# Tree products of one batch element dealt out anew between ScalarE and VectorE, inside the next element's work

### What is the reference?

```python
h = h + _L1_ffn_ref(...)      # f1: attention, then eight gated experts
h = h + _L2_attn_ref(...)     # a2: attention
h = h + _L2_ffn_ref(...)      # f2: a tree of 255 nodes, depth 7
...
# inside _L2_ffn_ref
for _ in range(DEPTH + 1):
    score = einsum('td,td->t', flat_x, w1s[current]) + b1s[current]
    choice = ((sign(score) + 1.0) / 2.0).astype(int32)
    current = current * 2 + choice + 1
path_weights = gelu(abs(logits), approximate=False)
for i in range(DEPTH + 1):
    t_i = einsum('td,tdo->to', flat_x, w2s[nodes_i]) + b2s[nodes_i]
    out = out + t_i * path_weights[:, i][:, None]
```

### What was edited?

The table of spots and the list of spots that VectorE takes are rewritten, so that VectorE takes 17 of 48 units. At `f1_lead`, `f1_rt` and `f2_path` ScalarE takes the first units ahead of its next instruction of the layer and the last two behind it; at `f1_rows` and `a2_rows` its single unit stands behind the evacuation. `f2_end` is gone; `f2_turned` (2) and `a2_probs` (3, inside the loop over the score tiles) are new. The 48 units, their matmuls and their additions stay.

```diff
@@ -863,7 +863,7 @@
                 yield at((5.3, 7.2)[s])
                 high(s)
             if side:
-                side(act, "f1_lead")
+                side(act, "f1_lead", 0, 3)
             for s in range(nt):
                 for n, later in zip(STACK_OF[0], (1.1, 3.2, 5.2)):
                     yield at(FIRST + STEP * s + later)
@@ -878,6 +878,8 @@
                         act.wait_ge(chan(f"{tag}_stack{i}", None).full, len(STACK_OF[i]) * (batch[0] * nt + s + 1))
                     high(s + 2)
             act.drain().then_inc(S(f"{tag}_stacked"), 1)
+            if side:
+                side(act, "f1_lead", 3)
 
         def dve_stack(dve, tag, nt, at):
 
@@ -1007,13 +1009,15 @@
             for i in range(3):
                 sp.dma_start(Q6[96 + i:97 + i, 0:NH * ne, :], MR[NH * ne * i:NH * ne * (i + 1), :]).then_inc(S(f"{tag}_mplaced"), 16)
 
-        def attend_act(act, tag, ne, at):
+        def attend_act(act, tag, ne, at, side=None):
             yield at(MAXIMA + 1)
             M = chan(f"{tag}_mrows", None)
             ps, w = M.get()
             act.wait_ge(M.full, w)
             act.activation(MR[0:3 * NH * ne, :].rearrange("p (c n) -> p c n", c=2), ps[0:3 * NH * ne, :, 0:CH],
                            ACT.Identity).then_inc(S(f"{tag}_mrow"), 1)
+            if side:
+                side(act, "f1_rows")
             SB = chan(f"{tag}_scoreT", None)
             ku = 0
             for e in range(ne):
@@ -1753,9 +1757,9 @@
             dve.drain()
 
         UNITS2 = 8 * T
-        SPOTS = dict(f1_n=2, f1_lead=5, f1_max=4, f1_rows=2, f1_place=2, f1_probs=2, f1_n2=3, f1_rt=5, f1_w96=4,
-                     a2_n=2, a2_parts=6, a2_rows=1, f2_n=3, f2_path=6, f2_end=1)
-        BY_DVE = ("f1_place", "f1_probs")
+        SPOTS = dict(f1_n=2, f1_lead=5, f1_max=4, f1_rows=1, f1_place=2, f1_probs=2, f1_n2=2, f1_rt=7, f1_w96=3,
+                     a2_n=2, a2_parts=5, a2_rows=1, a2_probs=3, f2_n=2, f2_path=5, f2_turned=2)
+        BY_DVE = ("f1_n", "f1_place", "f1_probs", "f1_n2", "a2_n", "a2_probs", "f2_n", "f2_turned")
         assert sum(SPOTS.values()) == UNITS2
 
         def units_of(spot, only=None):
@@ -1807,14 +1811,16 @@
             for k in units_of(spot, only):
                 tree_pe(pe, batch[0] - 1, k)
 
-        def side_act(act, spot):
-            if batch[0] > 0 and spot not in BY_DVE:
-                for k in units_of(spot):
+        def side_act(act, spot, a=0, b=None):
+            assert spot not in BY_DVE
+            if batch[0] > 0:
+                for k in units_of(spot)[a:b]:
                     tree_act(act, batch[0] - 1, k)
 
-        def side_dve(dve, spot):
+        def side_dve(dve, spot, a=0, b=None):
+            assert spot in BY_DVE
             if batch[0] > 0:
-                for k in units_of(spot):
+                for k in units_of(spot)[a:b]:
                     tree_dve(dve, batch[0] - 1, k)
 
         def tree_add_dve(dve, b):
@@ -1912,7 +1918,6 @@
             act.activation(wrq, PS[0:64, 4, 0:128], ACT.Identity)
             act.activation(wrk, PS[0:64, 5, 0:128], ACT.Identity)
             act.drain().then_inc(S("f1_wr"), 1)
-            side_act(act, "f1_n")
             A = chan("f1_proj", None)
             act_empty(act, A, F[0], D, scale=P("f1_ln1"), signal="f1_xT")
 
@@ -1925,22 +1930,22 @@
             straight(act_stack(act, "f1", 2, fill, natural, side_act))
             act_table(act, ACT.Exp)
             side_act(act, "f1_max")
-            side_act(act, "f1_rows")
-            straight(attend_act(act, "f1", 1, natural))
+            straight(attend_act(act, "f1", 1, natural, side_act))
             H = chan("f1_turn", None)
             act_empty(act, H, F[8], D, signal="f1_yT")
             act_norm(act, T, "f1_m")
-            side_act(act, "f1_n2")
             act_empty(act, H, F[0], 128, scale=P("f1_ln2"), signal="f1_x2T")
             act_softmax(act, lg2[:, :, 0:8], "f1_ps")
             act_table(act, ACT.Silu)
-            side_act(act, "f1_rt")
+            side_act(act, "f1_rt", 0, 5)
             act_empty(act, H, F[1], 96, signal="f1_w96T")
+            side_act(act, "f1_rt", 5)
             side_act(act, "f1_w96")
             experts_act(act, "f1e", KT1, ACT.Silu, None)
 
         def ffn1_dve(dve):
             dve_norm_twice(dve, of_batch(h_all), Xs, xn[:, :, :], T, 1e-5, 1e-6, "f1_n").then_inc(S("f1_normed"), 1)
+            side_dve(dve, "f1_n")
             tree_add_dve(dve, batch[0] - 2)
             R = chan("f1_rot", None)
             for s in range(2):
@@ -1984,6 +1989,7 @@
             dve.drain()
             dve.tensor_copy(twice(x2tok), xn[:, :, :].unsqueeze(2).broadcast_to([P0, T, 2, D])).then_inc(S("f1_n2"), 1)
             dve.tensor_tensor(of_batch(h_all), of_batch(h_all), Xs, ALU.add)
+            side_dve(dve, "f1_n2")
             Y = chan("f1_rt", None)
             for b in range(NB):
                 ps, w = Y.get()
@@ -2066,6 +2072,8 @@
                             pe.matmul(ps[0:P0, m, 0:CH], key[:, tcols(j)], q[:, cols(c)], start=(k == 0), stop=False)
                         ins = pe.matmul(ps[0:P0, m, 0:CH], ones3[:, :], MR[0:3, cols(c)], start=False, stop=True)
                     ins.then_inc(SB.full, 1)
+                if u in (1, 3, 6):
+                    side_pe(pe, "a2_probs", only=[u // 2 if u < 6 else 2])
                 if u >= 2:
                     i = u - 2
                     c, p = units[i]
@@ -2087,7 +2095,6 @@
 
         def attn2_act(act):
             act_norm(act, T, "a2", ACT.Exp)
-            side_act(act, "a2_n")
             A = chan("a2_proj", None)
             act_empty(act, A, F[0], D, signal="a2_xT")
             act_empty(act, A, F[1], 128)
@@ -2098,8 +2105,8 @@
             act.activation(KC[0:D, :], F[2][0:D, :], ACT.Identity)
             act.drain().then_inc(S("a2_high"), 1)
             side_act(act, "a2_parts")
+            act_empty(act, A, MR, 3, signal="a2_mrow")
             side_act(act, "a2_rows")
-            act_empty(act, A, MR, 3, signal="a2_mrow")
             SB = chan("a2_scoreT", None)
             for k in range(3 * NC):
                 ps, w = SB.get()
@@ -2112,6 +2119,7 @@
         def attn2_dve(dve):
             dve_norm(dve, of_batch(h_all), Xs, T, D, 1e-5, "a2")
             dve.drain().then_inc(S("a2_normed"), 1)
+            side_dve(dve, "a2_n")
 
             upper, lower = P("minus64", 0, 1), P("minus64", 1, 2)
             rq, rk = F[8], F[9]
@@ -2140,11 +2148,14 @@
                     dve.tensor_tensor(r8[0][:, :], r8[0][:, :], M3[:, :, i], ALU.add)
                     dve.drain()
             dve.drain().then_inc(S("a2_maxima"), 1)
+            side_dve(dve, "a2_probs", 0, 2)
             OC = chan("a2_o", None)
             for c in range(NC):
                 ps, w = OC.get()
                 dve.wait_ge(OC.full, w)
                 dve.tensor_copy(F[3][0:65, cols(c)], ps[0:65, 0:CH]).then_inc(OC.free, 1)
+                if c == 0:
+                    side_dve(dve, "a2_probs", 2)
             dve.drain().then_inc(S("a2_gathered"), 1)
             G = chan("a2_back", None)
             for b in range(NB):
@@ -2174,31 +2185,31 @@
             side_pe(pe, "f2_path", 10.2)
             pe_turn(pe, A, Ag[:, :, 0:128], 128, "f2_weights")
             pe_turn(pe, A, Ag[:, :, 128:256], 128, None)
+            side_pe(pe, "f2_turned")
             pe.wait_ge(S("f2_aT"), past("f2_aT") + 1)
             pe.wait_ge(V.free, V.n_put)
             upper, lower = NODE[batch[0] % 2]
             pe_tokens(pe, chan("f2_b2", singles(0, 2)), [(upper, P("f2_b2", 0, 64)), (lower, P("f2_b2", 64, 128))], D)
-            side_pe(pe, "f2_end")
 
         def ffn2_act(act):
             act_norm(act, T, "f2", ACT.Gelu)
-            side_act(act, "f2_n")
             A = chan("f2_turn", None)
             act_empty(act, A, F[0], D, signal="f2_xT")
-            side_act(act, "f2_path")
+            side_act(act, "f2_path", 0, 3)
             act.wait_ge(S("f2_path"), past("f2_path") + 1)
             act.activation(Lg[:, :, :], Lg[:, :, :], ACT.Abs)
             act.drain()
             act.activation(Lg[:, :, :], Lg[:, :, :], ACT.Gelu).then_inc(S("f2_gelu"), 1)
+            side_act(act, "f2_path", 3)
             upper, lower = NODE[batch[0] % 2]
             act_empty(act, A, upper, 128)
             act_empty(act, A, lower, 128, signal="f2_aT")
-            side_act(act, "f2_end")
 
         def ffn2_dve(dve):
             dve_norm(dve, of_batch(h_all), TREE_X[batch[0] % 2], T, D, 1e-5, "f2").then_inc(S("f2_normed"), 1)
             dve.memset(Ag[:, :, 0:1], 1.0)
             dve.memset(Ag[:, :, 255:256], 0.0)
+            side_dve(dve, "f2_n")
             V = chan("f2_logit", None)
             for t in range(T):
                 ps, w = V.get()
@@ -2218,6 +2229,7 @@
             dve.sem_inc(S("f2_path"), 1)
             dve.wait_ge(S("f2_gelu"), past("f2_gelu") + 1)
```

(1 more changed line is left out.)

### What did one profiled run look like?

One profiled execution on the slowest core, in us unless ns is written; L12 is line 12 of the kernel. 1 busy time (PEld: TensorE's weight loads), 2 busy tenths in 40 slices (PEclk: granted clock), 3 DMA queues, 4 the chain that ended last, 5 costly groups with the idle time before them and its releaser, 6 DMA issues.

```text
span 3232.6 us, 48623 instructions
## 1 busy us (share of the span) xinstructions
PE 2745.6 (85%) x18789; PEld 1707.9 (53%) x18789; DVE 1830.9 (57%) x3221; ACT 1385.0 (43%) x2857; POOL 605.6 (19%) x463
## 2 busy tenths in 40 slices
PE   8988788887887888898888789788889788887978
PEld 5555354554654647676453445345345465564746
DVE  6777564735726814553453443245325958768595
ACT  4445324244253252332554454455413536454453
POOL 3444200000000000000212121122143503324051
PEclk9999777886886898899998788789889999989899
DMA  3000000000000000000000000000000000000000
GB/s 145 6 1 1 1 2 1 1 2 1 1 2 1 1 2 1 30 25 1 1 1 1 1 1 1 0 1 1 1 0 1 1 4 1 1 4 1 4 1 4
DMA packets 11072, 20.40 MB, mean 6 GB/s; under 512 B 9449, under 2 KB 9689, under 8 KB 9945
## 3 DMA queue, kind: packets, MB, share of 16 engines
q1 hardware_dynamic: 10840, 17.29, 1.5%
HBM read 16.17 MB, written 0.76 MB: 5 GB/s over the span
## 4 chain that ended last, share of the span: by engine, by line
PE 48%; DVE 20%; DVEq 8%; issue 7%; ACT 6%; ACTq 2%; POOLq 2%; POOL 1%; PEldq 1%; PEld 1%; DMA 1%; SPq 1%
PE psum L416 7%; DVEq L2438 5%; PE psum L436 4%; PE psum L1776 4%; DVE SCB L2439 4%; PE psum L1777 4%; DVE mx L1042 3%; PE psum L997 3%; PE psum L980 3%; PE psum L455 3%; PE psum L932 2%; ACT sx_all L1790 2%; PE psum L1710 2%; PE psum L843 1%; ACT SCB L1029 1%
## 5 line engine op out<-in xcount | busy, mean ns | idle before, releaser
L416 PE MATMUL psum<-identb 128*128 128x128 bf16 x6065 | 404.4, 234 | 22.6 <-DVEq L2394 14.4
L416 PEld LDWEIGHTS psum<-identb 128*128 128x128 bf16 x6065 | 388.8, 106 | 54.3 <-issue 32.4
L2379 POOL TENSOR_TENSOR SCB<-SCB,FB 128x744 f32<-128x744 f32 x128 | 226.3, 1768 | 487.1 <-DVE SCB L2439 462.5
L1790 ACT ACTIVATE sx_all<-psum,weights 124x64 f32<-124x64 f32 x1056 | 230.1, 329 | 141.9 <-PE psum L1777 139.2
L1042 DVE TENSOR_REDUCE mx<-psum 124x2 f32<-124x248 f32 (+2 forms) x360 | 253.4, 755 | 46.7 <-PE psum L939 23.9
L1835 POOL TENSOR_TENSOR weights<-sx_all 124x512 f32<-124x512 f32 x24 | 32.0, 1332 | 1313.5 <-ACTq L1792 1304.1
L1838 POOL TENSOR_TENSOR weights<-weights,sx_all 124x512 f32<-124x512 f32 x144 | 160.5, 1115 | 558.1 <-ACTq L1792 502.8
L1029 ACT ACTIVATE SCB<-psum 124x744 f32<-124x744 f32 x360 | 216.4, 650 | 108.4 <-PE psum L983 80.0
L932 PE MATMUL psum<-FB 96*124 96x124 bf16 (+2 forms) x720 | 191.2, 344 | 49.1 <-DVE mx L1042 39.2
L2439 DVE TENSOR_TENSOR_SCAN SCB<-SCB,psum 128x743 f32<-128x743 f32 x128 | 217.8, 1701 | 10.1 <-issue 0.9
L1777 PE MATMUL psum<-tree_w,weights 127*124 127x512 f32 x384 | 215.2, 643 | 0.0
(11 more groups left out here) (446 smaller groups left out, 5346.3 us busy)
## 6 DMA issues: line engine op xcount, KB each, us to landing
weights<-pack_dram SPq DMA_DIRECT2D x3, 1497.0 KB, 10.4
tree_w<-selectors_dram SPq DMA_DIRECT2D x1, 2048.0 KB, 9.1
tree_w<-w2s_dram SPq DMA_DIRECT2D x1, 2048.0 KB
tree_w<-w2s_dram SPq DMA_DIRECT2D x1, 2032.0 KB
tree_w<-ups_dram SPq DMA_DIRECT2D x1, 1920.0 KB, 8.9
vtok<-x_dram SPq DMA_DIRECT2D x8, 186.0 KB
tree_w<-selectors_dram SPq DMA_DIRECT2D x1, 960.0 KB, 4.6
weights<-pack_dram SPq DMA_DIRECT2D x1, 790.0 KB, 4.0
```

The costliest lines, as they stand in the source:

```text
L416: pe.matmul(PS[:, bank, 384:512], identb[:, :], identb[:, :], start=True, stop=True)
L1790: ins = act.activation(RING[g % 3][:, d, :], TREE_BANKS[g % 2][0:P0, d * D:(d + 1) * D], ACT.Identity, scale=TREE_X[b % 2][:, t, 8 * m + d ...
L2379: pool.tensor_tensor(RC[k % 2], RS[k % 2], CS[k % 2], ALU.mult).then_inc(S(f"a3{dn}_read"), 1)
```

### What were the times without the change?

| | before |
|---|---|
| median of three runs | 3240.95 us |
| profiled execution, its own time | 3234.46 us |
| its span in the trace | 3232.6 us |
| TensorE busy | 2745.6 us (85%) |
| VectorE busy | 1830.9 us (57%) |
| ScalarE busy | 1385.0 us (43%) |
| GpSimd busy | 605.6 us (19%) |
| one element's stretch of the third loop, 1811.5 to 2093.0 us | 281.5 us: TensorE 240.09, VectorE 116.71, ScalarE 139.63, GpSimd 58.63; granted clock 0.85 |

### What happened to the run time?

Faster: a run takes 3.4% less time than it did.

The kernel takes 3129.03 us (median of 3117.19 to 3132.45) against 3238.57 us before, beside which it was timed: 0.9658 of the time, 95% interval 0.9623 to 0.9693. The forecast of 3195 us lay on the right side, and the gain was more than twice as large. The profiled execution took 3117.19 us, the shortest of its four.

The account below looks back on a forecast made before the run. The prediction took the third loop as a relay between engines, TensorE busy 240 of an element's 281.5 us. Some 23 us gained less 6 to 8 added, net 15 for three elements, 45 in all, gave 3195 us, between 3170 and 3222.

Parts of the forecast that it names:

- Where TensorE waited for ScalarE: Third loop, per element: fewer units ahead of ScalarE's chain links gain 6 us and some 5 in f2, nearly 3 at a2.
- the late units: In f2, two units put behind the absolute value meet the next evacuation, taking 1 us off its some 5 us gain.
- The first step that failed: Five spots of f1 and a2: shorter waits give about 1.5 us each, 8 us together, with no clock gain counted.
- The second step: Three units inside a2's score loop, where TensorE never waits, add about 1.9 us each: 6 to 8 us per element.
- The third step: Moving the last unit from the element's end to f2_turned saves a tail but delays the bias products: counted as zero.
- The sum: Some 23 us gained less 6 to 8 us added: net 15 us per element carrying units, 45 us in all.
- The other side: Units in a2_probs and f2_turned at half clock, 3.7 us each, cost 18 us per element: 3260 us; slower: 0.03.

### Why was the prediction right in direction and wrong in size?

The main cause: VectorE now takes the units of the tree that ScalarE had to multiply ahead of its evacuations behind the norms, eight of them by the new counts. That shortens waits of TensorE and, with them, the stretches at half the clock behind them; the second part was missing from the forecast. With these eight units put back on ScalarE (those at the first norm of f1, the second norm of f1, and the norms of a2 and f2) the kernel took 3178.4 us against 3129.0 after: 49 of the 110 us gained. Whether it is their place in line or VectorE's shorter time for a unit (0.69 us against 1.74) that counts was not told apart. With ScalarE's other units put back to their old places as well, the kernel took 3185.7 us, above that by no more than the spread of the runs. With the units of the element's end put back there, it took 3154.5 us: 25 us, of which 16.5 show in the third loop's trace. And the kernel before with dummy matmuls in TensorE's waits, no unit moved, took 3189.0 us against 3232.3 us beside it: 43 us from the clock alone. These figures overlap and are not to be added.

- **Where TensorE waited for ScalarE: right.** The forecast read that, in f2, the evacuation behind the norm could start 6 us sooner, and that the absolute value stood some 5 us too late behind the late units. Measured in the second element that carries units: 7.2 us (8.33 to 1.15 us from the start of the norm's last step) and 6.9 us (15.9 to 9.0 us from the first of these units). The first is the whole gain of its stretch (14.55 to 7.37 us from the score loop to the first logits). Of the second, little was left at its end: in the kernels with the eight units back, changing the places of ScalarE's other units made this stretch 3.8 us shorter, and the stretches to the experts and to the residual's end 3.8 and 2.4 us longer, where the forecast had 1 us for the late units. For a2's first evacuation nearly 3 us were expected; it came 3.1 us sooner in the element that the forecast read (3.58 to 0.52 us from the transposes' start) and 1.7 us in the one compared (2.23 to 0.51), where the stretch from the projections behind it to the score loop became 4.4 us shorter. That VectorE's 0.69 us per unit would fall in its own waits held where it was looked at: behind its two units at the norm of f2 it still waits 1.03 us for the first logits.
- **The first step that failed: the clock stood in the sum only as a cost.** Shorter waits raised the granted clock of an element from 0.85 to 0.94. At the start of f1 the forecast had about 1.5 us; 6.6 us were gained (17.18 to 10.63), with the clock of that stretch from 0.70 to 1.00. With the units at the norms back on ScalarE, the wait there was 2.53 us instead of 0.83, and the projections behind it took 1.44 us per pair instead of 0.78: 4.3 us of clock for 1.7 us of wait. The gains that the forecast put at 23 us per element were 29.6 us, by difference. The Trainium skill, in "TensorE: Matmul & The Clock Gate", Part 1 on the clock gate, says that the throttled state is the default and that activity releases it; the traces agree, 0.93 of the clock in that element with dummies and 0.85 without.
- **The second step: three units in a2's score loop at 6 to 8 us.** The loop grew by 0.7 us (23.52 to 24.24). The price was not far off, 5.3 us at the full clock: without them the loop takes 18.97 us. But before the change the loop ran at 0.78 of the clock, and the 4.5 us that it lost by that were returned (with dummies alone, 18.97 us too). The units themselves do not keep the clock up: with the old order put back, the loop with its three units ran at 0.88 and took 27.3 us. Moving the three units out of the kernel after left it at 3129.9 us.
- **The third step: the move from the element's end counted as zero.** In the second element that carries units the bias products start 8.2 us after the weights instead of 3.6, but behind the two units they run at the full clock and take 2.71 us instead of 5.22. So the residual ends only 2.1 us later, and the tail is 7.0 us shorter: 4.9 us gained. With the units back at the end, the engines met 8.4 us after the residual instead of 0.9, GpSimd's additions last.
- **The sum.** 23 less 8 plus 0 gave 15 us per element; 29.6 less 0.7 plus 4.9 makes 33.8 us (283.06 to 249.30). Over the three elements that carry units that is the loop's 104.6 us but for 3; some 5 us of the medians' 110 lie in the spread of the runs.
- **The other side.** The way to a slower kernel, units at 3.7 us each at half the clock, did not come: the score loop ran at 1.00. The two units before the bias products met part of it, the first taking some 2.8 us.

What the old order alone costs shows by itself in the kernel after with all of it put back: 3185.7 us, and 3161.4 us with dummies in TensorE's waits. So some 24 of its 57 us are clock. The other 32 must for the most part be the waits between the engines themselves; a rest of clock is in them too, as two of the three score loops still ran at 0.88 and 0.82. How much each of the changed counts per spot gives by itself was not tried.

### What carries over to other kernels?

A filler that waits in line ahead of an engine's next link can cost more than its own length (at the start of f1 here 6.0 us, where the unit in the way takes 1.75): look at what the engine that it keeps waiting does next, and at which clock. Where a stretch is bound by TensorE and the profile shows a granted clock below 1, price a removed wait as the wait plus the slow stretch behind it; dummy matmuls in the waits of the unchanged kernel measure that part in one run. Work that must be finished before all engines meet was better placed ahead of the last products of the stage, though these then started 4.6 us later. And putting a filler behind a link on the same engine helped little where another link came next: what it gave in one stretch was lost in two others.

### What did the runs show of the hardware that was not expected?

- Behind a wait of 2.53 us the clock came down, and the fall can come after the wait: in the profiled execution before, the first projections behind it still ran at full speed, and the later ones at half.

```profile
1810.62 0.89 PE L1865 MATMUL psum<-FB,weights 64*128 64x372 f32 x2 [2.53 <-ACTq L445]
1811.35 0.79 PE L1866 MATMUL psum<-FB 64*128 64x372 f32 x2
...
1812.87 1.44 PE L1866 MATMUL psum<-FB 64*128 64x372 f32 x2
```

- A busy engine is not an engine at the full clock: the score loop before was 23.40 us busy out of 23.52 at 0.78. With dummies in the waits ahead the same 72 matmuls took 18.97 us in two of the three elements, and in the other 23.56.
- The same wait does not always end in the same clock. With the old order and dummies, TensorE waits 1.70 us ahead of the score loop in each of the three elements, and the loop then ran at 0.88, 1.00 and 0.82. What decides between them was not tried.

```profile
1719.93:1747.35 27.42, 27.31 (x84) 11.81 (x84) 2.62 (x4) 6.23 (x8) 3.45 (x4) 0.88 0.00 0
1979.16:2003.39 24.23, 24.12 (x84) 10.75 (x84) 2.62 (x4) 6.23 (x8) 3.45 (x4) 1.00 0.00 0
2236.87:2265.79 28.92, 28.81 (x84) 12.32 (x84) 2.62 (x4) 6.23 (x8) 3.44 (x4) 0.82 0.00 0
```
